# Later rotations, seven x tiles in flight, a split wait for output weights, and a new order of w2 sums and sigmoids

## The edit

Four things are changed. Rotations of a group come three blocks behind it on VectorE instead of two. The buffers for x tiles at the beginning are seven instead of four; three of them lie where the staged pieces STG and EX come later, so staging begins after the last normalization. The swap of the first k group no longer stands between the x loads in the sync queue, and the group q (0, 0) is planned behind tile 10 instead of tile 8. Wo tiles 14 and 15 have a semaphore of their own, which TensorE waits for at `pc == 14` of a group. In the feed-forward part ScalarE does sigmoids ahead of the sums of |w2|, where three sums came before the first sigmoid.

```diff
 def need_of(u):
     n = {"v": 2 * u[-1] + 2, "k": 4 * u[-1] + 4, "q": 4 * u[-1] + 8}[u[0]]
-    return 12 if n > 8 else n
+    return 10 if u == ("q", 0, 0) else 12 if n > 8 else n
...
-        XI = at("XI", A0, 8192, F32)
+        XIA = at("XIA", A0, 8192, F32)
+        XIB = at("XIB", T0, 6144, F32)
...
-            for i in range(4):
-                y.dma_start(XI[:, i * 2048:(i + 1) * 2048], d_xl.ap()[i * 128:(i + 1) * 128, :]
+            for i in range(7):
+                y.dma_start(xi(i), d_xl.ap()[i * 128:(i + 1) * 128, :]
                             ).then_inc(l_x[i], 16)
...
-            for i in range(4, 12):
-                y.wait_ge(v_xn, i - 3)
-                y.dma_start(XI[:, (i % 4) * 2048:(i % 4 + 1) * 2048],
-                            d_xl.ap()[i * 128:(i + 1) * 128, :]).then_inc(l_x[i % 4], 16)
-                if i == 8:
-                    swap(USER[("k", 0, 0)])
+            for i in range(7, 12):
+                y.wait_ge(v_xn, i - 6)
+                y.dma_start(xi(i), d_xl.ap()[i * 128:(i + 1) * 128, :]).then_inc(l_x[i % 7], 16)
+            swap(USER[("k", 0, 0)])
+            y.wait_ge(v_xn, 12)
...
-                    if b == (XS[c - 1][1] + 4 if c else 0):
+                    if b == (XS[c - 1][1] + 5 if c else 0):
...
             for i in (14, 15):
-                g.dma_start(wo(i), d_wo.ap()[i]).then_inc(l_wo, 16)
+                g.dma_start(wo(i), d_wo.ap()[i]).then_inc(l_woc, 16)
...
-                    t.wait_ge(l_wo, 256)
+                    t.wait_ge(l_wo, 224)
                     t.wait_ge(v_at, 32 if tc >= 4 else 31)
                     for pc in range(lo, hi):
+                        if pc == 14:
+                            t.wait_ge(l_woc, 32)
...
-                for n in DONE_IN.get(b - 2, []):
-                    if b > 1 and n in ROPE_N:
+                for n in DONE_IN.get(b - 3, []):
+                    if b > 2 and n in ROPE_N:
                         rope(n)
...
                 for n in pre:
                     u = USERS[n]
-                    if need_of(u) == i - 1:
+                    if need_of(u) == i - 2:
                         evac(n)
             evac_x(11)
             for n in pre:
                 u = USERS[n]
-                if need_of(u) == 12:
+                if need_of(u) >= 10:
                     evac(n)
...
-            for j in range(NF + 3):
-                if j < NF:
-                    absum(1, j)
-                if j >= 3:
-                    sigmoid(2 * (j - 3))
-                    sigmoid(2 * (j - 3) + 1)
+            for j in range(NF):
+                sigmoid(2 * j)
+                sigmoid(2 * j + 1)
+
+                for k in ((j,) if j < 2 else (2 * j - 2, 2 * j - 1) if j < 5 else (j + 3,)):
+                    if k < NF:
+                        absum(1, k)
```

More of the change, by code:

```diff
@@ L367, in build_nc @@
         rotb = lambda j, W: ROT2[:, 0:W] if j % 3 == 2 else ROT[:, (j % 3) * 512:(j % 3) * 512 + W]
+        xi = lambda i: (XIA[:, (i % 7) * 2048:(i % 7) * 2048 + 2048] if i % 7 < 4 else
+                        XIB[:, (i % 7 - 4) * 2048:(i % 7 - 3) * 2048])
         vg = lambda kt: VG[:, kt * 128:(kt + 1) * 128]
@@ L396, in build_nc @@
         l_t = sem("l_t")
-        l_x = [sem("l_x%d" % i) for i in range(4)]
+        l_x = [sem("l_x%d" % i) for i in range(7)]
         l_wqk = [sem("l_wqk0"), sem("l_wqk1")]
@@ L404, in build_nc @@
         l_wo = sem("l_wo")
+        l_woc = sem("l_woc")
         l_bo = sem("l_bo")
@@ L928, in norm_local @@
                 sig(v.tensor_scalar(XN[:, (i % 2) * 2048:(i % 2 + 1) * 2048],
-                                    XI[:, (i % 4) * 2048:(i % 4 + 1) * 2048],
+                                    xi(i),
                                     LMV(i)[:, 0:1], LRS[:, i % 4:i % 4 + 1],
@@ L1091, in _ @@
             for i in range(12):
-                v.wait_ge(l_x[i % 4], 16 * (i // 4 + 1))
+                v.wait_ge(l_x[i % 7], 16 * (i // 7 + 1))
                 own()
-                stats4(XI[:, (i % 4) * 2048:(i % 4 + 1) * 2048], BNS(i))
+                stats4(xi(i), BNS(i))
                 own()
```

## The program it belongs to

```python
x = x + layernorm(attention(layernorm(x)))     # 8192 tokens, 2048 wide, 32 heads of 64, rope on q and k
x = x + layernorm(ffn(layernorm(x)))

def attention(x):            # heads 0..29: blocks of 1024 queries, keys from 512 before the block, causal
    ...                      # heads 30, 31: all 8192 keys, causal
    return out @ Wo.T + bo
def ffn(x):                  # w1, w2: 5632 x 2048; w3: 2048 x 5632
    hidden = sigmoid(x @ quantize(w1).T) * (x @ quantize(w2).T)
    return hidden @ quantize(w3).T
def quantize(w):             # needs the mean of |w| of the whole matrix first
    return clip(round(w / (mean(abs(w)) + 1e-8)), -1, 1)
```

## Where the time went without the edit

| what | value |
|---|---|
| time, median of 3 | 2188.27 us (2186.05 to 2372.97) |
| profiled execution | 2182.76 us, span of its slowest core 2180.8 us |
| spans of the 8 cores | 2160.9 to 2180.8 us |
| TensorE busy (PE) | 1960.8 us, 90% |
| VectorE busy (DVE) | 1331.5 us, 61% |
| ScalarE busy (ACT) | 907.0 us, 42% |
| PE busy from 0 to 120 us | 75.75 us |
| PE busy from 120 to 950 us | 743.05 us |
| DMA share from 40 to 50, 50 to 60, 60 to 70 us | 0.74, 0.19, 0.90 |
| PE's first scores, L780 | at 107.92 us |
| PE busy from 1360 to 1640 us | 278.63 us |

### Profiler output for the unedited kernel

How to read it: one execution, slowest core, us unless ns; L and a number is a source line. 1 busy time by engine, 2 the same in 40 slices (tenths; PEclk the granted TensorE clock), 3 DMA queues, 4 the chain that set the end, 5 groups by cost and what they waited for, 6 DMA issues and landing times.

```text
span 2180.8 us, 35773 instructions; the slowest of 8 cores (2160.9 to 2180.8 us)
## 1 busy us (share of the span) xinstructions
PE 1960.8 (90%) x11362; PEld 943.9 (43%) x11526; DVE 1331.5 (61%) x1893; ACT 907.0 (42%) x1263; POOL 32.1 (1%) x61
## 2 busy tenths in 40 slices
PE   4789888889798999885997789999999999999997
PEld 3544444445454455431333334444444444444443
DVE  5456666767676667632357645555477776664666
ACT  2354454555454555676672244444433222000004
POOL 0000000000000000001000000000000000000000
PEclk8899899999999999997999899999999999999999
DMA  8578878888888788739012288888799887433533
GB/s 230 150 191 210 213 218 222 237 229 252 217 246 230 210 230 223 237 127 196 21 39 116 80 306 307 304 304 300 266 339 342 307 308 270 174 137 134 193 136 154
DMA packets 108147, 469.31 MB, mean 215 GB/s; under 512 B 13504, under 2 KB 30656, under 8 KB 75072
## 3 DMA queue, kind: packets, MB, share of 16 engines
q1 hardware_dynamic: 99616, 432.82, 58.9%
q0 software_dynamic: 8208, 34.08, 9.4%
q10 hardware_dynamic: 144, 0.11, 0.0%
HBM read 480.46 MB, written 8.39 MB: 224 GB/s over the span
## 4 chain that ended last, share of the span: by engine, by line
PE 75%; DMA 11%; DVE 5%; issue 4%; ACT 4%; SPq 1%; DVEq 0%; ACTq 0%; POOL 0%; POOLq 0%
PE pS L852 18%; PE pU L702 11%; PE pS L894 6%; PE pU L711 6%; DMA STG<-w_t 5%; PE pAV L852 4%; PE pDN L852 4%; PE pU L737 4%; PE pAV L804 4%; PE pS L780 3%; PE pU L894 3%; DMA STG<-x_rest 3%; PE pU L721 2%; PE pDN L811 2%; PE pDN L894 2%
## 5 line engine op out<-in xcount | busy, mean ns | idle before, releaser
L852 PE MATMUL pS<-X,WT 128*128 128x512 bf16 x1847 | 415.2, 382 | 12.4 <-ACT HID L1381 8.7
L1389 ACT ACTIVATE JK<-FS 128x2048 bf16<-128x2048 f32 x88 | 168.1, 1910 | 352.1 <-DMA FS<-w_t 351.6
L1086 DVE TENSOR_SCALAR WT<-FS,ST 128x2048 bf16<-128x2048 f32 x130 | 167.2, 1286 | 233.1 <-PE pS L852 83.0
L1351 ACT ACTIVATE EX<-pS,CF 128x1024 bf16<-128x1024 f32 (+1 forms) x320 | 300.7, 989 | 12.2 <-PE pS L780 12.1
L702 PE MATMUL pU<-XL,WQK 128*128 128x512 bf16 x1184 | 283.5, 392 | 8.4 <-issue 5.0
L852 PEld LDWEIGHTS pS<-X,WT 128*128 128x128 bf16 x1888 | 185.7, 98 | 236.4 <-issue 17.4
L711 PE MATMUL pU<-WV,XL 128*128 128x256 bf16 x1536 | 187.5, 283 | 0.8 <-DMA WV<-wv_t 0.8
L702 PEld LDWEIGHTS pU<-XL,WQK 128*128 128x128 bf16 x1232 | 119.4, 101 | 154.1 <-issue 32.4
L1089 DVE TENSOR_TENSOR WT<-WT,LQ 128x2048 bf16<-128x2048 bf16 x132 | 161.7, 1225 | 14.1 <-DVE LQ L1087 0.5
L711 PEld LDWEIGHTS pU<-WV,XL 128*128 128x128 bf16 x1536 | 154.3, 102 | 35.0 <-issue 10.9
L1087 DVE TENSOR_SCALAR LQ<-FS,ST 128x2048 bf16<-128x2048 f32 x130 | 166.3, 1279 | 0.0
(11 more groups left out here) (153 smaller groups left out, 2061.6 us busy)
## 6 DMA issues: line engine op xcount, KB each, us to landing
FS<-w_t SPq DMA_DIRECT2D x218, 1024.0 KB, 7.0
STG<-x_rest SPq DMA_DIRECT2D x104, 512.0 KB, 6.2
STG<-x_rest_t SPq DMA_DIRECT2D x104, 512.0 KB, 5.8
STG<-w_t SPq DMA_DIRECT2D x88, 512.0 KB, 7.2
XI<-x_loc SPq DMA_DIRECT2D x12, 1024.0 KB, 8.8
ROT<-RAW SPq DMA_DIRECT2D x160, 64.0 KB, 3.8
WV<-wv_t POOLq DMA_DIRECT2D x8, 1024.0 KB, 12.9
WQK<-wq_t POOLq DMA_DIRECT2D x16, 512.0 KB, 8.8
```

Source lines behind the costliest of these rows:

```text
L852: ins = t.matmul(FB[n % 6], wtile(i)[:, dc * 128:(dc + 1) * 128], x2(dc, th), start=(dc == 0), stop=(dc == 15))
L1086: sig(v.tensor_scalar(WT[i % 4][:, :], src, RG(m), 0.5, ALU.mult, ALU.is_gt), v_own)
L1351: sig(s.activation(ex3(st)[:, :, c0:512], pS[k][:, :].rearrange("p (h q) -> p h q", h=2)[:, :, c0:512], AF.Exp, bias=BL(kt) if a < 15 else ...
L1389: sig(s.activation(JK[:, :], fs(p), AF.Abs, accum_out=SUMC[:, j:j + 1]), a_ab)
```

## A guess before measuring

TensorE was taken to bound the kernel, busy 1960.8 of 2180.8 us. Savings of 13 + 9.5 + 8 + 5, about 36 us, gave 2152 us, with a range of 2136 to 2171 us.

## Timing with the edit

The kernel now needs 1.0% less time.

The kernel after takes 2168.36 us (median of 4, 2162.84 lowest) against 2192.11 us for the kernel before in the same runs: a ratio of 0.9895, 95% interval 0.9851 to 0.9939. That is some 23 us won, about two thirds of the 36 us that were forecast; the time lies inside the predicted range, near its slow end.

The account below looks back on a forecast made before the run.

Parts of the forecast that it names:

- the beginning: Start of the kernel: of TensorE's 33.2 us wait for normalized tiles, seven x tiles in flight save some 13 us.
- the output weights: Output projection: TensorE's 11.0 us wait goes, as 14 matmuls and a block of attention run under the load; 9 to 10 us.
- the first sigmoids: Feed-forward part: TensorE's 8.7 us wait ends, as nothing it has filled stands behind three sums any more; 8 us.
- the rotations: VectorE's 33.9 us of waits for swapped rows, with TensorE's for AVC (32.0) and masks (19.8) behind; 5 us counted.
- The way to the other side: Later rotations keep three RAW buffers full, ScalarE's copies hold both pU banks; 60 us more against 31 won, 2217 us.
- bytes would limit the beginning: Start of the kernel: the bytes stay, DMA share already about 1.0 from 10 to 40 us, so not all 33.2 us count.

## Looking back

### Why the prediction was right in its direction and too large in its gain

The kernel became faster by 1.05% (ratio 0.9895, 0.9851 to 0.9939), from 2192.11 to 2168.36 us. The prediction said 2152 us: 13 us from the beginning, 9.5 from the output weights, 8 from the first sigmoids and 5 from the rotations. Cut by stretches, as means of the 8 cores, the four gave about 8, 6, 10 and 0 us. The mean spans of the two profiled executions differ by 19.1 us, as the attention stretch was 5.8 us longer in the kernel after; that stretch runs from the first scores to the first scores of the global heads, and over kernels with early and with late rotations its mean is the same (767.7 and 768.1 us).

**The main cause of the gain** is idle time of TensorE taken out in three places where nothing behind it had slack: the first sigmoids (10.0 us), the x loads at the beginning (7.8 us) and the wait for output weights (about 6 us). The sigmoids and the output weights alone gave 14.4 us (2172.48 us, one execution, against 2186.83 us), and the last 318.0 us of the kernel are the same in every kernel that was run.

**The rotations were forecast at 5 us and gave nothing that could be seen.** This step failed: the prediction took TensorE's waits for the copy AVC and for masks to stand behind VectorE's 33.9 us of waits for swapped rows. They do not. In the kernel before, 33.6 of these 33.9 us lie behind 935 us, in the blocks of the global heads, and all 32.0 us of waits for AVC ahead of 888 us. Rotations three blocks behind, put alone into the kernel before, gave a ratio of 1.0013 (0.9982 to 1.0044), and TensorE's waits in the attention stretch came to 61.3 us instead of 62.2 us as the mean of the cores. The list of waits does look different: under AVC 10.4 us instead of 29.9, under masks 5.7 instead of 14.8, under ScalarE's copy into RAW 32.0 instead of 0.6.

The name RAW is not the cause. At the start of a run of blocks TensorE waits for four semaphores: the copy AVC, ScalarE's copy of the denominators, its exponentials, and a count of its copies out of the banks pU, which a copy into RAW raises too. The count that TensorE needs there is that of a copy of v. In the kernel after, 71 waits of the attention stretch are listed under RAW (8 cores). In every one of them TensorE began 0.45 to 0.61 us after the semaphore of AVC rose, and the other three had stood high enough for 1.9 us or more, the count of copies for over 30 us. Measured from the copy into RAW, the same starts scatter from 0.02 us before it to 0.52 us after it. So AVC held TensorE, as the mean of the cores for 30.5 us before, 42.4 us with late rotations alone and 44.1 us in the kernel after.

The way to the other side that the prediction named was that late rotations keep the RAW buffers full and hold ScalarE. ScalarE was held, for 44.7 us with late rotations alone against 1.4 us, but the 60 us that this was priced at did not come, as TensorE was not waiting for these copies. One such place in the kernel after (timeline, start us, us, what; in brackets the idle time ahead and its releaser):

```profile
331.92 1.15 ACT L1356 ACTIVATE EX<-pS,CF 128x1024 bf16<-128x1024 f32 x1
...
338.09 2.50 DVE L1013 TENSOR_REDUCE ST<-STG 128x1 f32<-128x1024 f32 x2 [7.61 <-DMA STG<-w_t]
...
341.36 0.42 DVE L972 TENSOR_TENSOR KB<-RAW,ROT 128x512 bf16<-128x512 bf16 x1
341.71 0.69 DVE L1127 COPY AVC<-pAV 128x512 f32<-128x512 f32 x1
341.88 0.60 ACT L1261 ACTIVATE RAW<-pU 128x512 bf16<-128x512 f32 x1 [8.82 <-DVE KB L972]
...
342.86 1.06 PE L809 MATMUL pAV<-EX,VR 128*64 128x512 bf16 x4 [7.56 <-ACT RAW L1261]
```

Read from the bottom: TensorE stood 7.56 us and began at 342.86 us, 0.46 us after the copy AVC had ended (342.40 us); the exponentials that it needs had ended at 333.07 us. AVC stood in VectorE's program order behind a rotation and a sum over a piece of w1, and VectorE had waited 7.61 us for that piece to land. ScalarE's copy into RAW, released by the same rotation, ended at 342.48 us and gave the wait its name. The stall is made by the load, and the place of the rotations does not touch it. Two runs showed it for the whole stretch. With one more RAW buffer in the kernel after, ScalarE was held for 3.7 instead of 51.8 us, and still TensorE's waits under AVC and RAW together were 37.8 us (44.1 without it), at a stretch of 769.7 instead of 772.0 us; 37.0 of them now stood under AVC. With seven eighths of each w1 piece not loaded and VectorE's work the same, TensorE's waits fell from 66.9 to 34.2 us, the stretch was 36.1 us shorter and the kernel at a ratio of 0.9740 (0.9673 to 0.9807). The Trainium skill, "Perfetto Trace Analysis", section "Optimization Strategy", says that the same gap repeating on the engine that should be full can mean too few buffers. Here the measurement decides otherwise: the gap before pAV that is listed under RAW repeats ten times in the slowest core, and a further RAW buffer left the stretch where it was, within the scatter.

**The beginning was forecast at 13 us and gave 7.8**, 101.3 instead of 109.1 us to the first scores. The term was mis-sized: it counted the 13.1 us gap of VectorE before the fifth tile as won. That gap did shrink, to 3.97 us, but a new one came behind tile 8. In the kernel after:

```profile
28.20 2.47 DVE L927 BATCH_NORM_STATS2 ST<-XIB 128x6 f32<-128x512 f32 x4 [3.97 <-DMA XIB<-x_loc]
...
52.56 0.53 SPq L547 DMA_DIRECT2D ROT<-RAW  x1
...
59.75 0.42 DVE L969 TENSOR_TENSOR ROT<-ROT,SL 128x512 bf16<-128x512 bf16 x1 [4.39 <-DMA ROT<-RAW]
...
61.14 2.47 DVE L927 BATCH_NORM_STATS2 ST<-XIA 128x6 f32<-128x512 f32 x4
...
65.49 1.86 PE L674 MATMUL pS<-CB,XN 128*128 128x128 bf16 x16 [8.59 <-DVE XN L933]
```

The change moved the swap of the first k group out of the x loads, but VectorE still rotates that group after tile 8. VectorE stood 4.39 us for the swapped rows, the rotation began at 59.75 us and tile 9 stood behind it, although its data had landed at about 53.7 us. The granted clock and the DMA share say the same (columns: PE, PEld, DVE, ACT, POOL busy, granted clock, DMA share, GB/s):

```profile
60.00:70.00 10.00, 4.51 (x30) 3.67 (x31) 9.38 (x16) 2.80 (x5) 0.00 (x0) 0.51 0.00 0
```

No DMA moved anything from 60 to 70 us, and TensorE was granted 0.51 of full speed in that slice, about the lower of its two levels (1.2 and 2.4 GHz), after an idle stretch of 8.59 us. With that one rotation put behind the last tile the first scores came at 94.2 us, 14.9 us earlier than in the kernel before, and the kernel took 2152.61 us (ratio 0.9844, 0.9818 to 0.9871). So the 13 us were there to be had. That bytes would limit the beginning was right up to 56 us only (DMA share 0.98 to 1.03 from 10 to 56 us).

**The output weights were forecast at 9 to 10 us and gave about 6.** The wait was 11.2 us as the mean of the cores before and 7.1 after (5.6 with split wait and sigmoids alone); the stretch from the global heads' first scores to the projection was 6.6 and 6.2 us shorter. The term took for granted that the first 14 tiles had landed when TensorE came to them. They had not, and the trace of the kernel before shows it: tiles 12 and 13 were issued at 986.2 us and took up to 45.3 us, so they landed by about 1032 us, only 5 us ahead of tiles 14 and 15, which were issued at 1020.96 us and took up to 15.4 us. A wait that names the last of several loads says nothing of when the others came. The Trainium skill, "DMA: Bandwidth & Descriptors", section "Issuing engines are not separate DMA queues", states that DMAs from all issuing engines run on the same 16 engines and interleave. The trace agrees: two 64 KB swaps that the sync engine issued between 980 and 1060 us, beside GpSimd's loads of output weights, took a median of 7.8 us, and the first two of the kernel, at 56 us and a DMA share of 0.19, took 2.2 and 1.9 us.

**The first sigmoids were forecast at 8 us and gave 10.0**, 619.7 instead of 629.7 us from the first w1 to the first w3 matmul. The mechanism was right: before, two sigmoids stood behind sums of |w2| that waited for loads (and behind the load of their own table, 1.28 us at 1271.38 us), and TensorE for the sigmoids; after, they run at once, and the sums catch up while TensorE works. ScalarE's timeline, before and then after:

```profile
1262.84 1.91 ACT L1389 ACTIVATE JK<-FS 128x2048 bf16<-128x2048 f32 x1 [3.76 <-DMA FS<-w_t]
...
1269.36 1.91 ACT L1389 ACTIVATE JK<-FS 128x2048 bf16<-128x2048 f32 x1 [4.52 <-DMA FS<-w_t]
...
1272.68 1.08 ACT L1381 ACTIVATE HID<-pS 128x512 bf16<-128x512 f32 x2
```

```profile
1250.22 1.08 ACT L1386 ACTIVATE HID<-pS 128x512 bf16<-128x512 f32 x2
1254.76 1.91 ACT L1394 ACTIVATE JK<-FS 128x2048 bf16<-128x2048 f32 x1 [3.46 <-DMA FS<-w_t]
```

The wait itself was 7.6 us as the mean of the cores (5.7 to 10.0). The rest is, by an estimate, the clock after it, which the forecast left out. In the slowest core (core 6) of the kernel before, the waiting stretch and the one behind it:

```profile
1264.00:1273.00 9.00, 0.72 (x4) 0.11 (x2) 4.67 (x4) 4.45 (x6) 0.00 (x0) 0.69 0.97 360
1273.00:1278.00 5.00, 4.36 (x11) 1.66 (x13) 2.74 (x3) 3.74 (x6) 0.00 (x0) 0.54 0.96 347
```

After the 8.7 us without a matmul the granted clock was 0.54 from 1273 to 1278 us, nearly the lower of the two levels, which cost 5.0 x (1 - 0.54) = 2.3 us; in the kernel after it was 1.00 from 1256 to 1290 us. The mean wait of 7.6 us and these 2.3 make 9.9 of the 10.0 us. On core 6 itself the wait of 8.7 us and 2.3 make 11.0 of 12.5 us, so the rest is not wholly accounted for.

What stays open: why the kernel with the first rotation late gained up to 9 us behind the first scores besides the 7.1 us ahead of them; by the ratios it may be 4 us, the scatter of the cores in the attention stretch covers about half of the 9, and it was not tried further. Whether late rotations are worth a few us in the kernel after is not settled by the times: with rotations two blocks behind put back there the ratio was 0.9936 (0.9913 to 0.9960) against 0.9895 (0.9851 to 0.9939), in another session, while the attention stretch was 767.9 us and no longer. For the output weights, the wait fell by 4.1 us and the stretch by 6.6 us; the other 2.5 us were not traced.

### What to carry to other kernels

Before a wait of one engine is put down to a wait of another, look whether the two lie at the same place in the trace. A wait for several semaphores carries the name of the one that rose last; compare the start of the waiting instruction with the end of each candidate. Then follow the chain down to the first wait that no engine makes, here a staged load: work moved elsewhere behind it changes the names and not the stall. When a wait names one load or one operation, look up when the others of its set were ready before counting the whole wait as won. Taking a wait off the DMA queue's program is not enough while the compute engine's program keeps the same operation in the same place.

### What the runs showed of the hardware

- A wait of TensorE costs more than its length: after 8.70 us without a matmul the granted clock was 0.54 over the next 5 us, after 8.59 us the slice around it had 0.51. Taking out a wait of 7.6 us (mean of 8 cores) shortened the stretch by 10.0 us.
- With more x tiles in flight each one takes longer at the same total rate: a median of 20.3 us from issue to landing for eight tiles and 27.9 us for the other four with seven in flight, 8.8 us for all twelve with four, at 248 and 249 GB/s from 0 to 40 us. The two swaps of rows of the first k group (64 KB each) took 5.0 and 6.5 us beside these loads, and 2.2 and 1.9 us in the kernel before, issued with no x load in flight.
- TensorE began 0.45 to 0.61 us after the semaphore of the copy AVC rose, in every wait that this copy ended (149 in the attention stretch of the kernels before and after, 8 cores).
- Sums of |w| and sigmoids follow each other on ScalarE without a table load between them once the first sigmoid's table is in: 1.28 us once at 1248.92 us, and none at the switches from 1250 to 1285 us.
